# Top-1 experts in a decoder kernel: first product formed transposed, one run over all tiles, the next stage's preparation moved in

### What does this kernel compute?

```python
# top-1 of 8 experts, hidden width 512; the kernel adds x and takes a layernorm
logits = jnp.einsum('btd,ed->bte', x, router_w)
expert_ids = jnp.argmax(jax.nn.softmax(logits, axis=-1), axis=-1)
mask = jax.nn.one_hot(expert_ids, E, dtype=x.dtype)
h = jnp.square(jax.nn.relu(jnp.einsum('btd,edh->ebth', x, expert_fc)))
out_e = jnp.einsum('ebth,edh->ebtd', h, expert_proj)
output = jnp.einsum('ebtd,bte->btd', out_e, mask)
...
# state space: projection of u into z, x, B, C and the step sizes dt (2 columns)
zxbcdt = jnp.einsum('bld,ed->ble', u, in_proj_w)
dt = jax.nn.softplus(zxbcdt[..., s4:] + dt_bias)
A = -jnp.exp(A_log)
```

### What does the change do?

The first product now has the expert's weight, copied by ScalarE to a fixed place, as the stationary operand and the turned tile as the moving one, in four parts; its result is already transposed. All 39 tiles stand in one unrolled run, loaded and stored in four cuts, with the stores issued by SyncE. The state space's weights are turned after those of the experts, during the scatter; its turned X, step-size products and bias are done during the gather. Semaphores are cleared by GpSimd inside the stage.

```diff
+CUTS0 = (0, 3, 15, 27, SORTED)
...
-        turn_bank, fc_bank, hT_bank, y_bank = bank[0:2], bank[2:4], bank[4:6], bank[6:8]
+        turn_bank, hT_bank, nw_bank, dt_bank, y_bank = bank[0:2], bank[2:4], bank[4:6], bank[4], bank[6:8]
...
# SyncE
-            sp.sem_inc(tile_turned, BATCH)
-            with sp.Fori(0, BATCHES) as i:
-                for k, (lo, hi) in enumerate(HALVES):
-                    sp.wait_ge(tile_turned, i * BATCH + hi)
-                    sp.dma_start(x_in[:, lo:hi, :], x_tiles[:, bass.ds(i * BATCH + lo, hi - lo), :]).then_inc(x_loaded[k], 16)
+            for k in range(len(CUTS0) - 1):
+                lo, hi = CUTS0[k], CUTS0[k + 1]
+                sp.dma_start(x_in[:, lo:hi, :], x_tiles[:, lo:hi, :]).then_inc(x_loaded[k], 16)
+            for k in range(len(CUTS0) - 1):
+                lo, hi = CUTS0[k], CUTS0[k + 1]
+                sp.wait_ge(y_ready, hi)
+                sp.dma_start(y_tiles[:, lo:hi, :], y_out[:, lo:hi, :]).then_inc(y_stored, 16)
...
# GpSimd
+            for sem in used:
+                pool.sem_clear(sem)
...
# ScalarE
+            act.wait_ge(loaded["L1_attn"], 16 * n_loads["L1_attn"])
+            act.activation(nx["neg_a"][:], nw["A_log"][:], ACT.Exp).then_inc(neg_a_ready, 1)
+            act.wait_ge(place_ready, 1)
+
+            def take_tile(j):
+                act.wait_ge(tile_turned, j + 1)
+                if j >= 2:
+                    act.wait_ge(fc_ready, j - 1)
+                act.activation(xT[j % 2][:], turn_bank[j % 2][:, 0:P], ACT.Copy)
+                act.activation(fc_now[j % 2][:].rearrange("p (a h) -> p a h", a=1), w["fc"][:, bass.ds(act.value_load(expert[0:1, j:j + 1], min_val=0, max_val=E0 - 1), 1), :],
+                               ACT.Copy).then_inc(tile_ready, 1)
...
+            for j in range(SORTED + 2):
+                if j < SORTED:
+                    take_tile(j)
+                if j >= 2:
+                    square(j - 2)
+            for i in range(GROUPS // 2):
                 for p in range(2):
                     act.wait_ge(var_ready, i * 2 + (p + 1))
                     act.activation(std[p][:], mv[p][:, 0:GB, 1], ACT.Sqrt, bias=eps[:, 0:1]).then_inc(std_ready, 1)
+                for p in range(2):
+                    g = i * 2 + p
+                    act.wait_ge(nx_turned, g + 1)
+                    act.activation(nx["xT"][:, g * N:(g + 1) * N], turn_bank[g % 2][:], ACT.Copy).then_inc(nxT_ready, 1)
...
# TensorE, the tile's products and the order of the run
-                    pe.matmul(fc_bank[j % 2][:], xT[j % 2][:], w["fc"][:, bass.ds(e[j], 1), :], start=True, stop=True).then_inc(fc_ready, 1)
...
-                    for c in range(CHUNKS0):
-                        last = pe.transpose(hT_bank[j % 2][:, c * P:(c + 1) * P], hid[j % 2][:, c * P:(c + 1) * P], ident[:])
-                    last.then_inc(h_turned, 1)
...
+                for c in range(CHUNKS0):
+                    last = pe.matmul(hT_bank[j % 2][:, c * P:(c + 1) * P], fc_now[j % 2][:, c * P:(c + 1) * P], xT[j % 2][:], start=True, stop=True)
+                last.then_inc(fc_ready, 1)
...
+            for j in range(SORTED + 3):
+                if j < SORTED:
+                    turn(j)
+                if 1 <= j < SORTED + 1:
+                    fc(j - 1)
+                if j >= 3:
+                    proj(j - 3)
+            pe.wait_ge(tile_ready, SORTED)
+            pe.wait_ge(w_ready, 2 + rounds)
+            for g in range(GROUPS):
+                pe.wait_ge(x_ready, g + 1)
+                if g >= 2:
+                    pe.wait_ge(nxT_ready, g - 1)
+                for s in range(GB):
+                    last = pe.transpose(turn_bank[g % 2][:, s * T:(s + 1) * T], X[:, g * GB + s, :], ident[:])
+                last.then_inc(nx_turned, 1)
+                if g:
+                    step_sizes(g - 1)
+            step_sizes(GROUPS - 1).then_inc(dt_summed, 1)
...
# VectorE
-                        dve.tensor_scalar(hid[j % 2][:], fc_bank[j % 2][:], 0.0, None, ALU.max).then_inc(hid_ready, 1)
+                    dve.tensor_scalar(hid[j % 2][:], hT_bank[j % 2][:], 0.0, None, ALU.max).then_inc(hid_ready, 1)
...
+            dve.wait_ge(dt_summed, 1)
+            dve.tensor_tensor(nx["dt"][:], dt_bank[:, 0:B * HEADS1].rearrange("p (b h) -> p b h", h=HEADS1),
+                              nw["dt_bias"][:].unsqueeze(1).to_broadcast([P, B, HEADS1]), ALU.add)
...
# state space, TensorE (what goes on the other engines goes with it)
-            turn_x(0)
-            turn_x(1)
...
-                if g == -1:
-                    for n in range(2, GROUPS):
-                        turn_x(n)
-                    steps_in_time()
...
-                clear(nc, used)
```

More of the change, by code:

```diff
@@ L328, in gated_recurrence @@
     return m.sems
[L331 to L339, removed]
 HEADS0, DEPTH0 = 16, D // 16
@@ L723 @@
 SORTED = (B * T + E0 * (P - 1)) // P
-BATCH = 13
-HALVES = ((0, 7), (7, BATCH))
-assert SORTED % BATCH == 0
+CUTS0 = (0, 3, 15, 27, SORTED)
 def weights_3(weight, weight_over, a, fc, proj):
@@ L732, in weights_3, with top1_experts @@
     weight_over("L0_ffn.proj", proj, a["L0_ffn_expert_proj"].rearrange("e d h -> d e h"))
-def top1_experts(nc, X, w, ident, eps, loaded, n_loads):
+def top1_experts(nc, X, w, ident, eps, loaded, n_loads, used, nx, nw, sem_stack):
     with ExitStack() as stack:
-        m = Memory(nc, stack, "t1_")
+        m = Memory(nc, stack, "t1_", sem_stack)
         bank = m.banks()
-        turn_bank, fc_bank, hT_bank, y_bank = bank[0:2], bank[2:4], bank[4:6], bank[6:8]
+        turn_bank, hT_bank, nw_bank, dt_bank, y_bank = bank[0:2], bank[2:4], bank[4:6], bank[4], bank[6:8]
         sorted_x = nc.dram_tensor("sorted_x", (SORTED * P, D), F32).ap()
@@ L763, in top1_experts @@
         place_f, place = m.sb("place_f", [P, B]), m.sb("place", [P, B], mybir.dt.uint32)
-        x_in, y_out = m.sb("x_in", [P, BATCH, D]), m.sb("y_out", [P, BATCH, D])
+        x_in, y_out = m.sb("x_in", [P, SORTED, D]), m.sb("y_out", [P, SORTED, D])
         xT, hid, hidT = m.sb2("xT", [P, P]), m.sb2("hid", [P, HID0]), m.sb2("hidT", [P, HID0])
-        y = m.sb("y", [P, B, D])
-        res, stats, mv = m.sb2("res", [P, GB, D]), m.sb2("stats", [P, GB, 6]), m.sb2("mv", [P, GB + 1, 2])
+        y, fc_now = x_in[:, 0:B, :], xTg
+        res, stats, mv = xg, m.sb2("stats", [P, GB, 6]), m.sb2("mv", [P, GB + 1, 2])
         std, rstd = m.sb2("std", [P, GB]), m.sb2("rstd", [P, GB])
@@ L773, in top1_experts @@
         cleared, scattered = m.sem("cleared"), m.sem("scattered")
-        x_loaded, y_stored = [m.sem(f"x_loaded{k}") for k in range(2)], [m.sem(f"y_stored{k}") for k in range(2)]
-        tile_turned, tile_ready, fc_ready, hid_ready = m.sem("tile_turned"), m.sem("tile_ready"), m.sem("fc_ready"), m.sem("hid_ready")
-        h_turned, hidT_ready, proj_ready, y_ready = m.sem("h_turned"), m.sem("hidT_ready"), m.sem("proj_ready"), m.sem("y_ready")
+        x_loaded, y_stored = [m.sem(f"x_loaded{k}") for k in range(len(CUTS0) - 1)], m.sem("y_stored")
+        tile_turned, tile_ready, fc_ready = m.sem("tile_turned"), m.sem("tile_ready"), m.sem("fc_ready")
+        hid_ready, hidT_ready, proj_ready, y_ready = m.sem("hid_ready"), m.sem("hidT_ready"), m.sem("proj_ready"), m.sem("y_ready")
+        neg_a_ready, x_ready, nx_turned, nxT_ready, dt_summed = m.sem("neg_a_ready"), m.sem("x_ready"), m.sem("nx_turned"), m.sem("nxT_ready"), m.sem("dt_summed")
         gathered = [m.sem(f"gathered{k}") for k in range(GROUPS // 2)]
@@ L780, in top1_experts @@
         rounds = E0 * CHUNKS0 // 4
-        BATCHES = SORTED // BATCH
         @block.sync
@@ L815, in _ @@
                 pool.indirect_dma_start(sorted_x, bass.IndirectOffsetOnAxis(ap=place[:, b:b + 1], axis=0), X[:, b, :], None).then_inc(scattered, 16)
-            for k in range(2):
-                pool.wait_ge(y_stored[k], 16 * (BATCHES + 1))
+            pool.wait_ge(y_stored, 16 * (len(CUTS0) - 1))
             for b in range(B):
@@ L831, in _ @@
                                    ACT.Copy).then_inc(l_ready, 1)
[L832 to L852, removed]
@@ L853, in _ @@
-            with act.Fori(0, GROUPS // 2) as i:
+            act.wait_ge(loaded["L1_attn"], 16 * n_loads["L1_attn"])
[8 more added lines that the diff above has]
+                               ACT.Copy).then_inc(tile_ready, 1)
@@ L854, in _, with square @@
+            def square(j):
+                act.wait_ge(hid_ready, j + 1)
+                if j >= 2:
+                    act.wait_ge(proj_ready, j - 1)
+                act.activation(hidT[j % 2][:], hid[j % 2][:], ACT.Square).then_inc(hidT_ready, 1)
+            for j in range(SORTED + 2):
+                if j < SORTED:
+                    take_tile(j)
+                if j >= 2:
+                    square(j - 2)
+            for i in range(GROUPS // 2):
                 for p in range(2):
@@ L856, in _, with step_sizes @@
```

(134 more changed lines are left out.)

### Where does the old version spend its time?

One profiled execution on the slowest core, in us unless ns is written; L12 is line 12 of the kernel. 1 busy time (PEld: TensorE's weight loads), 2 busy tenths in 40 slices (PEclk: granted clock), 3 DMA queues, 4 the chain that ended last, 5 costly groups with the idle time before them and its releaser, 6 DMA issues. The chain is left out here.

```text
span 1567.8 us, 23358 instructions
## 1 busy us (share of the span) xinstructions
PE 1220.5 (78%) x7786; PEld 987.0 (63%) x7787; DVE 913.1 (58%) x1993; ACT 818.9 (52%) x1634; POOL 686.0 (44%) x615
## 2 busy tenths in 40 slices
PE   3444587746099607888689999999999799999997
PEld 1222587746066406666568778877877778788885
DVE  2666388743033262788345666666667467778665
ACT  4554566331022204777456666666666465555554
POOL 0000368432500160011436556655756447776765
PEclk9666699775599856999679999999999689999999
DMA  8500000001211113000000000000000043343341
GB/s 163 164 0 0 0 2 1 1 27 51 64 45 43 32 44 87 1 1 1 1 1 1 2 1 1 1 1 1 2 1 2 0 118 123 117 134 126 128 125 61
DMA packets 70538, 65.57 MB, mean 42 GB/s; under 512 B 16760, under 2 KB 49442, under 8 KB 70306
## 3 DMA queue, kind: packets, MB, share of 16 engines
q1 hardware_dynamic: 61090, 57.02, 12.7%
q0 software_dynamic: 2048, 4.20, 0.9%
q10 hardware_dynamic: 7296, 3.02, 0.8%
HBM read 54.38 MB, written 9.83 MB: 41 GB/s over the span
## 5 line engine op out<-in xcount | busy, mean ns | idle before, releaser
L2017 POOL TENSOR_TENSOR t_hidden_part<-t_hidden,t_hidden_part 128x512 fp32r<-128x512 f32 x136 | 175.8, 1294 | 92.7 <-ACT t_hidden_part L2067 91.8
L2087 ACT ACTIVATE t_act_gate<-t_bank 128x512 f32<-128x512 f32 x136 | 81.1, 596 | 99.5 <-PE t_bank L2137 99.1
L2324 DVE TENSOR_TENSOR t_bank<-t_act_gate,t_bank 128x512 f32<-128x512 f32 x128 | 88.8, 694 | 65.4 <-PE t_bank L2137 34.9
L2137 PE MATMUL t_bank<-t_xT_high,t_wT_high 128*128 128x512 f32 x272 | 108.5, 399 | 0.5
L2137 PE MATMUL t_bank<-t_xT_low,t_wT_high 128*128 128x512 f32 x272 | 106.8, 393 | 0.0
L2137 PE MATMUL t_bank<-t_xT_high,t_wT_low 128*128 128x512 f32 x272 | 106.3, 391 | 0.0
L2331 DVE TENSOR_TENSOR t_hidden<-t_bank,t_combine 128x512 f32<-128x512 f32 x128 | 88.3, 690 | 4.1
L590 PE MATMUL la_bank<-L_xattn_dense_w,la_spread 128*128 128x128 f32 x512 | 70.6, 305 | 24.8 <-DVE la_res L693 24.8
L2067 ACT ACTIVATE t_hidden_part<-t_hidden 128x512 fp32r<-128x512 f32 x136 | 85.1, 626 | 7.9 <-DVE t_hidden L2331 7.4
L1512 POOL TENSOR_TENSOR L_xattn_Wkv<-L_xattn_Wkv,sa_top 128x960 f32<-128x960 f32 x32 | 57.4, 1792 | 67.8 <-DVE sa_top L1781 67.8
L2137 PE MATMUL t_bank<-t_hidden_part,t_wT_high 128*128 128x512 f32 x272 | 86.2, 398 | 0.3 <-POOL t_hidden_part L2017 0.3
(11 more groups left out here) (398 smaller groups left out, 3472.5 us busy)
## 6 DMA issues: line engine op xcount, KB each, us to landing
t_combine<-weights_of SPq DMA_DIRECT2D x256, 128.0 KB, 2.9
sorted_x<-t_zeros SPq DMA_DIRECT2D x1, 2496.0 KB, 10.3
X<-in_x SPq DMA_DIRECT2D x4, 512.0 KB, 8.0
L_ffn_fc<-in_L_ffn_expert_fc SPq DMA_DIRECT2D x1, 2048.0 KB
L_ffn_proj<-in_L_ffn_expert_proj SPq DMA_DIRECT2D x1, 2048.0 KB
out<-X SPq DMA_DIRECT2D x8, 256.0 KB, 3.0
ctx<-in_ctx SPq DMA_DIRECT2D x1, 1920.0 KB, 16.7
t_x_in<-sorted_x SPq DMA_DIRECT2D x3, 448.0 KB, 3.7
```

The costliest lines, as they stand in the source:

```text
L2017: pool.tensor_tensor(parts[1][u % (LAG1 + 1)][:], hidden[u % 4][:], parts[0][u % (LAG1 + 1)][:], ALU.subtract).then_inc(hidden_ready, 1)
L2087: act.activation(act_gate[u % 2][:], gate_bank[u % 2][:], ACT.Silu).then_inc(act_ready, 1)
L2137: done = pe.matmul(dst[:], weights[k], moving[l], start=(first and n == 0), stop=(last and n == 2))
L2324: dve.tensor_tensor(dst[:], act_gate[u % 2][:], up_bank[u % 2][:], ALU.mult).then_inc(product_ready, 1)
```

### What were the times without the change?

| event in the trace | us |
|---|---|
| last X of the linear attention written (ScalarE) | 343.52 |
| first instruction of the top-1 experts | 347.94 |
| scatter by GpSimd, first to last issue | 381.75 to 422.13 |
| first tile turned | 427.48 |
| last tile's result copied out | 535.98 |
| last store issued; first gather issued | 536.14; 540.24 |
| last gather issued | 579.19 |
| last X normalised; first instruction of the state space | 588.09; 588.35 |
| ScalarE's copy of a turned tile (128x128); its squaring (128x512) | 0.27; 0.60 |
| TensorE's granted clock, 427 to 464, 464 to 500, 500 to 536 | 0.90, 1.00, 1.00 |
| the same, 372 to 427, 536 to 588, 588 to 620 | 0.56, 0.54, 0.71 |

### What happened to the run time?

The edit saved 3.2% of the run time.

The changed kernel takes 1521.59 us, the median of four runs (1520.09 to 1521.65), against 1572.46 us for the kernel before in four runs (1568.33 to 1575.85): a ratio of 0.968, with a 95% interval of 0.966 to 0.971. The forecast was 1539 us with a range of 1525 to 1555; the kernel is faster than its lower end. The runs of the kernel before spread over 7.5 us, and the profiled one, at 1569.51, lies 3 us under their median: the medians differ by 50.9 us, the profiles by less.

A forecast was written before the change was run, and what follows sets the result against it. TensorE was taken to bound the tile loop, GpSimd the scatter and gather, and a serial chain over ScalarE, TensorE and VectorE the state space's start; -19 - 17 + 4 - 4 + 1 gave -35, so 1539 us, range 1525 to 1555.

The forecast's parts named there:

- the tile of 2.50 us: Tile loop: TensorE fills each tile without gap, 0.21 + 0.96 + 0.43 + 0.90 us for turns and products.
- The gain of the form itself: Tile loop: transposed first product without hidden turn makes a tile 2.1 us with waits, saving 0.4 x 39, about 16 us.
- The seams between the batches: Tile loop: without the refills between batches, about 4 us more are gained.
- ScalarE's register load: Tile loop: ScalarE, with one more 512-wide copy, stays under 2.1 us unless this load costs over 0.6 us.
- The way to a slower kernel: Tile loop: waiting for ScalarE leaves TensorE at 1.2 GHz, 55 us more, kernel near 1612 us; chance of slower 0.03.
- The gain in front of the state space: Before the first decay broadcast: 31.6 us shrink to 13 to 15 us as preparation moves earlier, -17 us.
- the tail behind the normalisation: After the gather: the last group's turn, copy, products and bias trail the normalisation, +4 us.
- hidden under the gather: Gather: turns, weights and small products move under it; GpSimd paces it and its 40 us stay.
- the block that clears semaphores: Between stages, 343.5 to 347.9: this block goes, -4 us.
- The last store: End of the tile loop: the last store is twice as long, +1 us.

### Why was the prediction wrong?

**The main cause.** Between the two profiled executions the kernel gained 47.9 us, where the terms of the forecast add up to 35, because the tile loop gained 29.1 us (108.50 to 79.36) and not 19. With the old first product put back in the one unrolled run, the loop took 101.8 us and the kernel 1544.29; so the form of the product gave 22.4 us of the 29.1, and the one run over all tiles, with its four cuts of loads and stores, 6.7. Most of the rest is the state space's preparation (16.9 us gained, 5.9 given back) and the block that cleared semaphores (4.2).

**The step that failed: the tile of 2.50 us was read as TensorE's own work, "with no gap".** The forecast took the distances between the starts of TensorE's rows for its work, kept the 0.21 for the turn in the new tile and added 0.1 for waits: 2.1 us. But these distances add up to the period whatever sets it. The old tile was in fact paced by a ring over two engines. ScalarE copied the turned x behind its squaring, the squaring waited for TensorE's hidden turn, and the next first product waited for the copy. With x copied by VectorE in the old form, the tile took 2.30 us (loop 93.2). So 0.20 of each 2.50 us was the ring's, 39 x 0.20 = 7.8 us in all (8.6 between the two loops, 101.8 to 93.2). The change removed the ring with the hidden turn, as the squaring now reads VectorE's result from SBUF, and the new tile is 1.90 us with TensorE's weight loads in one unbroken row.

**The gain of the form itself came out as forecast, but not by the sum that gave it.** Against the old form without the ring it is 2.30 - 1.90 = 0.40 us a tile, 15.6 us for 39 tiles (13.8 between the two loops, 93.2 to 79.4). The forecast had 0.4 as well, from a first product shorter by 0.06, no hidden turn (0.43) and 0.1 of new waits. Measured without the ring, the first product took 0.86 us in the old form and 0.89 in the new, so it saved nothing; the hidden turn gave all of it, and the new waits did not come. That the two sums agree is luck.

The busy shares held a hint: matmuls covered 93% of the old loop, weight loads only 66%. The Trainium skill, "Perfetto Trace Analysis", section "Identifying the Most-Contended Engine", says that matmul busy time is no good measure of how close TensorE is to its limit, and to take the weight loads' busy share and the share of peak FLOPs instead. The traces agree as to the matmuls: they covered 93% although 0.20 us of each tile was the ring's. As to the weight loads they agree for the changed kernel, whose tiles TensorE paces (96%); but in the old form without the ring, where it paces them too, the loads cover only 75% (70.08 of 93.2 us), as each of two loads there serves 512 columns. What tells the wait in these traces is where the first product's load stands: with the ring it starts 0.01 us ahead of its matmul (475.12 and 475.13), without it 0.11 us ahead, during the turn's matmul (480.24 and 480.35).

**The seams between the batches were worth more than forecast.** 4 us were forecast for two refills; with the old product the one run took 6.7 us off the loop. Emptying the changed kernel's pipeline twice cost 4.7 us. What the other 2 us are stays open.

**ScalarE's register load did not bind.** The forecast let it cost up to 0.6 us a tile; it shows as 0.35 us of issue time, and ScalarE is done within the 1.90 us, with some 0.1 to spare. From 429 to 497 us, TensorE's weight loads waited for the copied weight twice, 0.7 us in all. The way to a slower kernel, TensorE left at 1.2 GHz by a loop that waits, did not come: the granted clock over the loop is 0.96 (0.97 before).

**The gain in front of the state space was right, the tail behind the normalisation too small.** From the state space's first row to its first broadcast 31.65 us became 14.80, -16.9 where -17 was forecast. The tail, from the last normalised X to the state space's first instruction, grew by 5.9 us, not 4: the last group's turn stood behind an earlier group's step products (552.39 to about 554.1), at the lower clock (0.51 granted from 500.4 to 558.8). With the preparation put back the kernel took 1536.65 us, so the move is worth 15 us by the medians, 13.7 by the profiles. That it would stay hidden under the gather was right as well: from the first gather's issue to the last X normalised it took 48.27 us (47.85 before).

**The small terms.** With the block that clears semaphores gone, 4.15 us went between the stages (4 forecast). The last store, twice as long, cost nothing: 3.95 us from the last result to the first gather (4.26 before), where +1 was forecast. The small first cut was left out of the sum; the first tile is turned 1.6 us sooner after the stage's start, 1.1 of it between the load's issue and the turn (3.65 to 2.53 us). The sum itself is rounded twice: 15.6 and 4 for the loop make 19.6 and not 19, and 1539 starts from 1574 us and not from the median of 1575.07 then known; neither explains the miss.

The range, 1525 to 1555, was too narrow at its lower end by 3 us. A tenth of a microsecond in the tile is 3.9 us of the kernel here; the range had to hold the case in which waits inside the tile go as well.

### What carries over to other kernels?

The distances between one engine's rows add up to a stage's period even where that engine waits, so the sum does not make it the limit: follow what released each row for one full turn of the loop, and see whether the chain crosses engines. An operation that leaves a pipelined loop may also take a dependence out of it, and a copy on an engine with room to spare can be free; here the room was used up to some 0.1 us a tile. Serial preparation in front of a stage is worth its length when another engine paces the stage before it, as GpSimd's gather did here, less the tail that its last piece leaves (16.9 less 5.9 us).

### What did the runs show of the hardware that was not expected?

A short wait ahead of a matmul cost more than the wait. In the old form with x copied by ScalarE, the first product started 0.10 us later after the turn, and its slot was 0.10 us longer as well, 0.96 against 0.86 when x came from VectorE: its weight load started only when the product was due. The Trainium skill, "TensorE: Matmul & The Clock Gate", section "Architectural detail: the array is 16× 32×32, not 1× 128×128", says that TensorE can pull weight loads ahead of matmuls in flight; the trace agrees where no wait stands between (the product's load and the turn's matmul both start at 480.24).

The part of the state space behind its first broadcast, which no kernel here changes, did not always take the same time. From the broadcast to an early step of the softmax attention (its first masked scores in the buffer L_xattn_Wkv) it took 180.1 us before (620.0 to 800.1), 178.1 in the changed kernel, 180.2 with the old product, 178.0 with the preparation put back, and 183.9 in the kernel emptied after tiles 13 and 26. It goes with the granted clock: 0.67 and 0.71 in the two stretches of 10 us after the broadcast before, 0.82 and 0.83 in the changed kernel, 0.84 and 0.83 with the preparation put back, 0.67 and 0.71 with the old product; the kernel emptied twice has 0.67 and 0.69, and 0.60 once more 120 us on. So about 2 us of the changed kernel's gain lie in a part that the change does not touch, and more than half of what the kernel emptied twice lost (5.3 of 8.7 us by the spans) is not the drains' own. Why the clock rose sooner in some of them is open, and with one profile of each it is not shown to be the changes' doing.
